# Moving the token-shift mixes of the feed-forward part between the rounds of an attention and feed-forward kernel

### Which function is being tuned?

```python
def attn(h):                        # 16 heads of 64, blocks of 512 tokens
    q, k, v = rope(h @ Wq.T + bq), rope(h @ Wk.T + bk), h @ Wv.T + bv
    # each block of 512 queries sees its own block and the one before it,
    # keys j with i <= j <= i + 512 of those 1024
    return banded_softmax(q, k, v) @ Wo.T + bo

def ffn(x):                         # x_prev: x shifted by one token, zero first
    xr = mu_r * x + (1 - mu_r) * x_prev      # receptance mix
    xk = mu_k * x + (1 - mu_k) * x_prev      # key mix
    return sigmoid(xr @ W_r.T) * (square(relu(xk @ W_k.T)) @ W_v.T)

x = x + layernorm(attn(layernorm(x)))
x = x + layernorm(ffn(layernorm(x)))
```

### Which lines change?

VectorE does mixes 0 to 2 ahead of the first mask of round 0 (they followed it), mixes 3 and 4 behind that mask, and mixes 8 and 9 (the first two receptance mixes) at the end of round 0. Round 1 has mixes 10 to 13, and round 2 only 14 and 15, the last one ahead of `square(b, 6)`. ScalarE has two more `older` at the end of round 0, as many in round 1 as before, and two fewer at the end of round 2. No instruction is added or taken away.

```diff
@@ VectorE, round r
             for r in range(8):
+                if fin and r == 0:
+                    for m in range(3):
+                        mix(b, m)
                 if att:
                     if r > 0:
                         norm_av(it, r - 1, 0)
                     mask(it, r, 0)
                 if fin:
                     if r == 0:
-                        for m in range(5):
-                            mix(b, m)
+                        mix(b, 3)
+                        mix(b, 4)
                     elif r == 1:
                         square(b, 0)
                     elif r == 2:
                         square(b, 3)
                         square(b, 4)
-                        mix(b, 12)
+                        mix(b, 14)
                         square(b, 5)
@@ after the second mask of the round
                     if r == 0:
-                        for m in range(5, 8):
+                        for m in range(5, 10):
                             mix(b, m)
                     elif r == 1:
                         square(b, 1)
-                        mix(b, 8)
-                        mix(b, 9)
-                        square(b, 2)
                         mix(b, 10)
                         mix(b, 11)
+                        square(b, 2)
+                        mix(b, 12)
+                        mix(b, 13)
                     elif r == 2:
-                        mix(b, 13)
-                        mix(b, 14)
+                        mix(b, 15)
                         square(b, 6)
-                        mix(b, 15)
@@ ScalarE, round r
                 evict(r, 1)
                 if fin and r < 3:
-                    older(b, (5, 8, 12)[r])
+                    older(b, (5, 10, 14)[r])
                 if att:
                     exp(it, r, ns - 1)
                 evict(r, 2)
                 if fin and r < 3:
-                    older(b, (6, 9, 13)[r])
+                    older(b, (6, 11, 15)[r])
                 evict(r, 3)
                 if fin and r == 0:
                     older(b, 7)
-                elif fin and r < 3:
-                    older(b, (10, 14)[r - 1])
-                    older(b, (11, 15)[r - 1])
+                    older(b, 8)
+                    older(b, 9)
+                elif fin and r == 1:
+                    older(b, 12)
+                    older(b, 13)
```

### Where does the old version spend its time?

The page is one execution under the profiler, slowest core; times in us unless marked ns, Lnnn a source line. Parts: engine busy times, 40 slices in busy tenths (PEclk is TensorE's granted clock), DMA queues, the critical chain, the costliest instruction groups (busy, mean ns, idle before and its releaser), DMA issues.

```text
span 2398.2 us, 37418 instructions; the slowest of 8 cores (2364.1 to 2398.2 us)
## 1 busy us (share of the span) xinstructions
PE 2011.6 (84%) x13210; PEld 872.1 (36%) x13456; DVE 1568.6 (65%) x3082; ACT 1221.6 (51%) x1453; POOL 671.3 (28%) x740
## 2 busy tenths in 40 slices
PE   2626798998989799898989989898998989898947
PEld 1213343443434344343433434343443434343413
DVE  2424667675776767577677767666776857767554
ACT  3311663736554373755636374654736274663733
POOL 0432315041151504114050503215050411405021
PEclk9758999999999999899999999999999999999978
DMA  9895565555558665555666755665567656575231
GB/s 229 287 312 146 145 178 161 135 153 149 172 152 202 148 137 158 154 165 146 170 179 145 206 131 155 156 185 134 144 201 155 173 151 161 147 159 168 83 95 61
DMA packets 302754, 388.96 MB, mean 162 GB/s; under 512 B 215792, under 2 KB 215920, under 8 KB 298992
## 3 DMA queue, kind: packets, MB, share of 16 engines
q1 hardware_dynamic: 285296, 323.64, 51.3%
q10 hardware_dynamic: 17280, 62.92, 8.7%
HBM read 292.11 MB, written 44.04 MB: 140 GB/s over the span
## 4 chain that ended last, share of the span: by engine, by line
PE 56%; DMA 11%; ACT 10%; DVE 9%; POOL 8%; issue 4%; SPq 2%; ACTq 0%; DVEq 0%; POOLq 0%
PE pj L595 10%; PE pj L618 9%; PE pj L571 9%; PE av L550 7%; PE pj L639 6%; POOL yb L1175 5%; DMA h2T<-ht 5%; ACT oa L1040 4%; DMA aT<-ao 4%; ACT P L984 3%; PE sA L532 3%; PE sB L532 3%; PE sA L504 3%; PE sA L470 2%; PE sB L470 2%
## 5 line engine op out<-in xcount | busy, mean ns | idle before, releaser
L1141 POOL TENSOR_TENSOR small<-small 128x1 f32<-128x1 f32 x128 | 81.6, 641 | 1165.0 <-DVE small L737 1165.0
L984 ACT ACTIVATE P<-sB,small 128x1024 bf16<-128x1024 f32 (+1 forms) x304 | 324.6, 1068 | 152.6 <-PE sB L532 151.7
L984 ACT ACTIVATE P<-sA,small 128x1024 bf16<-128x1024 f32 (+2 forms) x304 | 311.2, 1024 | 110.6 <-PE sA L532 103.6
L571 PE MATMUL pj<-xk,ring 128*128 128x512 bf16 x981 | 249.2, 395 | 69.9 <-DVE xk L863 58.3
L595 PE MATMUL pj<-ring,xr 128*128 128x512 bf16 x976 | 257.3, 396 | 54.8 <-DVE xr L863 50.1
L504 PE MATMUL sB<-hfm,ring 128*128 128x512 bf16 x935 | 229.4, 398 | 36.1 <-DVE P L788 34.8
L550 PE MATMUL av<-vx,P 128*128 128x65 bf16 x4480 | 188.0, 198 | 81.4 <-DVE P L814 80.6
L1040 ACT ACTIVATE oa<-h2T,small 128x512 f32<-128x512 bf16 x256 | 175.6, 718 | 142.7 <-DMA h2T<-ht 112.1
L1011 ACT ACTIVATE yb<-yb,small 128x1024 f32<-128x1024 f32 x64 | 75.9, 1233 | 333.0 <-POOL small L1153 333.0
L618 PE MATMUL pj<-res,kact 128*128 128x512 bf16 x962 | 239.1, 379 | 3.3
L504 PE MATMUL sA<-hfm,ring 128*128 128x512 bf16 x952 | 216.5, 379 | 26.5 <-DVE P L788 26.1
(11 more groups left out here) (81 smaller groups left out, 2934.9 us busy)
## 6 DMA issues: line engine op xcount, KB each, us to landing
xs<-x SPq DMA_DIRECT2D x94, 512.0 KB, 4.5
ring<-wk_bf SPq DMA_DIRECT2D x64, 512.0 KB, 5.9
ring<-wr_bf SPq DMA_DIRECT2D x64, 512.0 KB, 5.3
out<-yb SPq DMA_DIRECT2D x64, 512.0 KB, 4.8
ring<-wk_bf ACTq DMA_DIRECT2D x60, 512.0 KB, 6.5
oa<-x SPq DMA_DIRECT2D x34, 512.0 KB, 8.2
ring<-wv_bf SPq DMA_DIRECT2D x30, 512.0 KB, 6.4
ring<-wq_bf SPq DMA_DIRECT2D x30, 512.0 KB, 7.2
```

Source lines behind the costliest of these rows:

```text
L571: m = e.matmul(pj[dk % 2][:, :], t[:, o:o + 128], xk[:, BS * ci:BS * (ci + 1)], start=ci == 0, stop=ci == 7)
L984: e.activation(out=view(buf, BS * s + qlo, [[2560, 2], [1, BS - qlo]]), in_=view(sS[i % 2], qlo, [[BS, 2], [1, BS - qlo]]), func=AF.Exp, s ...
```

### How long did it take before?

| what | before |
|---|---|
| median time of 3 runs | 2405.63 us (2399.11 to 2546.62) |
| profiled execution: time, span of its slowest core | 2400.64 us, 2398.2 us |
| spans of the 8 cores | 2364.1 to 2398.2 us |
| TensorE matmul (PE) busy | 2011.6 us, 84% |
| VectorE (DVE) busy | 1568.6 us, 65% |
| ScalarE (ACT) busy | 1221.6 us, 51% |
| GpSimd (POOL) busy | 671.3 us, 28% |
| mean granted TensorE clock of that core | 0.936 |
| DMA, mean | 162 GB/s |

### What happened to the run time?

Run time went down by 3.3%.

The changed kernel took 2321.89 us (median of 4 runs, 2317.58 to 2326.74) against 2402.37 us before. The ratio is 0.9671 with a 95% interval of 0.9638 to 0.9705, about 79 us off. Ratios here leave runs out in which one die was disturbed.

A forecast was written before the change was run, and what follows sets the result against it. The prediction took TensorE, busy 84% of the span and in order, to bound the rounds. It summed 43 us (receptance wait), 8 us (value evictions) and 6 us (key wait) to 57 us off, predicting 2350 us, range 2330 to 2380 us.

The forecast's parts named there:

- The wait itself: TensorE before the receptance groups: 50.1 us in 16 waits, about 3.1 us each; 2.7 us off in each, 43 us.
- the sum: Whole kernel: 43 + 8 + 6 = 57 us off, near 2349 us.
- the waits for value evictions: Round 0: share 4 loses ScalarE's 1.69 us stand; TensorE regains 7.8 us, less about 2 us staying at share 7.
- 6 us before the key groups: TensorE before the key groups, 58.3 us in 13 waits: some 0.4 us less per iteration, 6 us in all.
- The last key eviction: End of round 2: ScalarE did the last two older shares behind it, at 1001.69; mix 15 ended at 1004.19.
- two mixes fewer in round 2: Round 2: the last share then stands ahead of the last key eviction; mix 15 should end near 1001.5.
- The way to the other side: Masks of round 1 held up: TensorE waits 3 us more in each of 16 iterations, about 2400 us; within 2%, chance 0.37.

### Why the prediction had the direction and the cause right, and the size too small

**The main cause of the measured outcome** is that the receptance mixes finish sooner, so that TensorE's wait for them nearly goes and the matmuls behind it run at the higher clock. With only these mixes and ScalarE's shares for them (its part of a mix) moved, the kernel took 0.9747 of the time before, 61 of the change's 79 us; with only the three key mixes moved ahead of the first mask it took 0.9925, 18 us. The two add up to the whole.

**The wait itself was sized rightly.** The forecast took 2.7 us off the wait before the receptance groups in each of 16 iterations, 43 us. The mean over the cores fell from 3.00 to 0.27 us, which makes 44 us.

**The step that failed is the sum: it had no term for TensorE's clock.** The forecast added up the waits that would go, 57 us in all, and took the matmuls behind them to last as long as before. In the mean over the cores the span fell by 72.7 us, of which TensorE's idle time (stretches over 0.15 us) gave 51, from 349 to 298 us, and its matmuls 21: the same instructions took less time. Behind the 3 us wait the granted clock stood for a part of the rounds at the lower of its two levels, 1.2 GHz, in 57 of 112 iterations; after the change it did so in none. Four receptance matmuls took 1.86 us at the lower level and 1.02 at the upper, and one such stretch of rounds had a mean clock of 0.94, where after the change it has 1.00. The rounds from the first receptance group to the value projection took 44.21 us before and 43.21 after, with 0.1 us of idle time in both; 1.0 us in 15 iterations is 15 us. The projections behind them got 0.52 us shorter at the same idle time, 8 us more. The cause of the 15 us was tested apart: with the wait in place but filled with ten unused matmuls, the same rounds took 43.26 us. The trace of the kernel before had the term already: the receptance group behind the 2.95 us wait stood there with four matmuls in 1.86 us. "TensorE: Matmul & The Clock Gate" of the Trainium skill says (section "HAM oscillation — how this bites in real kernels") that a wait between bursts of matmuls can let the clock fall, so that the next burst starts slowly. This trace agrees in some iterations, with 1.86 us for four matmuls, and not in others, where a wait of 3.17 us was followed by a granted clock of 1.00.

**Round 0 gave part of its gain back.** The forecast was 8 us from the waits for value evictions (ScalarE's copies that free the banks of the value projection) and 6 us before the key groups. The eviction wait went from 0.82 us per iteration to none in the mean over the cores, 12 us. The wait before the key groups fell only from 2.44 to 2.17 us, 4 us, since ScalarE's share for the last key mix still follows the last value eviction. But about 8 us came back in round 0: the waits for ScalarE's exponentials rose from 0.87 to 1.26 us per iteration and those for VectorE's rotation of queries and keys (rope) from 0.51 to 0.63. With the 44 us above, the waits gave about 52 of the 57 us forecast.

**The last key eviction was less than half of what held the last receptance mix, mix 15.** The forecast named ScalarE's last share for it, standing behind that eviction (the copy of the last key group's result), and counted on two mixes fewer in round 2 as well. With the last two shares put ahead of the eviction and nothing else changed, the kernel took 0.9883 of the time, and the wait fell by 1.1 us of the 2.7. The last share was then the third of three in a row on ScalarE and ended 0.42 us after TensorE's last score block, and mix 15 began 0.48 us after it, behind two mixes and a square on VectorE.

**The way to the other side did not come.** It was that two more shares and mixes at the end of round 0 hold up the masks of round 1. TensorE's waits for exponentials within the key groups stayed, 0.40 us per iteration before and after.

**Open:** the filler alone took 5 us off, with an interval from 14 off to 4 more, so the clock's 15 us is a reading of the stage's length and not of a time. How much of it comes through to the end by itself was not settled. With the receptance mixes alone moved, too, 44 us of the wait and 15 us of these rounds come near the 61 us measured only because two further terms cancel: round 0 came out 0.82 us longer per iteration and the projections 0.71 us shorter.

### What carries over to other kernels?

Where TensorE waits for another engine, read the matmuls behind the wait too: if they run at the lower clock, removing the wait can give back more than its length, as far as a later wait does not take it up. A value that a later stage needs whole is held by its last part; look in every in-order engine at what stands ahead of that part, and move it into idle time of an earlier round. Stage times before and after, with the idle time in them, tell a shorter wait from a faster clock.

### What had not been expected of the hardware

A wait of 3 us did not always cost clock: after one of 2.95 us four matmuls took 1.86 us, while a stretch behind a wait of 3.17 us had a granted clock of 1.00. Filling 2.3 us of the wait with unused matmuls brought those rounds down by 0.95 us in the mean, yet the kernel's time by 5 us only (14 off to 4 more): the next round 0 was 0.65 us longer, since ScalarE's first shares there, and the exponentials behind them, came no sooner after the output projection (29.7 us before, 30.2 us here).
